# High-by-high attention scores as 64-row matmuls in both halves of the TensorE array, for two groups together

## The diff under test

Key tiles of odd number are now stored with their low part in rows 0 to 63 and their high part in rows 64 to 127. In slots that run layer 0, at every even group, four matmuls of 64 rows compute the high-by-high products of this group and the next: the even tiles in the upper half of the array, the odd ones in the lower half, alternating, each into a PSUM bank of its own. They wait until ScalarE has read the scores of the group just before, since both buffers are opened. Then, at each group, one 128-row matmul per tile adds both mixed products, and one the mask. The low-by-low product is left out there. In the slots that run layer 1 alone the three matmuls stay as they were.

```diff
-                                kk[:, i, :, 1, :], k_s[:, k, :].rearrange("p (h f) -> p h f", h=H), kk[:, i, :, 0, :], ALU.subtract
+                                kk[:, i, :, 1 - i, :], k_s[:, k, :].rearrange("p (h f) -> p h f", h=H), kk[:, i, :, i, :], ALU.subtract
...
-                            act.activation(kk[:, i, :, 0, :], k_s[:, k, :].rearrange("p (h f) -> p h f", h=H), ACT.Copy).then_inc(khi, 1)
+                            act.activation(kk[:, i, :, i, :], k_s[:, k, :].rearrange("p (h f) -> p h f", h=H), ACT.Copy).then_inc(khi, 1)
...
-                    def scores(A, i, g, anew, block):
-                        m = A * GROUPS + g
+                    def scores_high(A, i, g):
                         if g == 0:
                             pe.wait_ge(qT_ready, A + 1)
-                            if isinstance(A, int) and A == 0:
-                                pe.wait_ge(nm0_made, 4)
                         if g % 4 == 0:
                             pe.wait_ge(kT_in[g // 4], A * 16 + 16)
+                        need(pe, e_ready, A * GROUPS + g)
+                        for jt in range(2 * g, 2 * g + 4):
+                            t = jt % 2
+                            rows = slice(t * F, (t + 1) * F)
+                            dst = psS[jt // 2 % 2][:, t * IB : (t + 1) * IB]
+                            nc.tensor.matmul(dst, kT[rows, jt * P : (jt + 1) * P], qT[rows, i, t, :], start=True, stop=False)
+
+                    def scores(A, i, g, anew, block, paired):
+                        if paired and g % 2 == 0:
+                            scores_high(A, i, g)
+                        if not paired:
+                            if g % 4 == 0:
+                                pe.wait_ge(kT_in[g // 4], A * 16 + 16)
+                            need(pe, e_ready, A * GROUPS + g - 1)
+                        if g == 0 and isinstance(A, int) and A == 0:
+                            pe.wait_ge(nm0_made, 4)
                         if anew and g % 2 == 0:
                             pe.wait_ge(nmT_in[g // 2], block * 16)
-
-                        need(pe, e_ready, m - 1)
                         for t in range(2):
                             jt = 2 * g + t
                             dst = psS[g % 2][:, t * IB : (t + 1) * IB]
-                            for kind in range(2):
-                                nc.tensor.matmul(dst, kT[:, jt * P : (jt + 1) * P], qT[:, i, kind, :], start=(kind == 0), stop=False)
+                            if not paired:
+                                nc.tensor.matmul(dst, kT[:, jt * P : (jt + 1) * P], qT[:, i, t, :], start=True, stop=False)
+                            nc.tensor.matmul(dst, kT[:, jt * P : (jt + 1) * P], qT[:, i, 1 - t, :], start=False, stop=False)
                             last = nc.tensor.matmul(dst, maskI[:], nmT[:, jt, :], start=False, stop=True)
                         last.then_inc(s_ready, 1)
...
-                                scores(s.A, s.i, k + 2, s.masked_anew, s.ab)
+                                scores(s.A, s.i, k + 2, s.masked_anew, s.ab, s.gat)
                             if s.att_next and k + 2 >= GROUPS:
-                                scores(s.A + 1, 1 - s.i, k + 2 - GROUPS, s.next_masked_anew, s.ab + 1)
+                                scores(s.A + 1, 1 - s.i, k + 2 - GROUPS, s.next_masked_anew, s.ab + 1, s.gat)
```

## The program it belongs to

```python
def _L0_gnn_ref(h, adj, W, a):                       # graph attention, 8 heads of 64
    hp = jnp.einsum('nd,hdf->hnf', h, W)
    e = jax.nn.leaky_relu(f_src[:, :, None] + f_dst[:, None, :], ALPHA)
    att = jax.nn.softmax(jnp.where(adj[None] > 0, e, NEG_FILL), axis=-1)
    return jax.nn.elu(jnp.einsum('hij,hjf->hif', att, hp) ...)

def _L1_gnn_ref(x1, x2, v, adj):                     # masked attention, 8 heads of 64
    q = x1.reshape(n, HEAD_SIZE, -1).transpose(1, 0, 2) * SCALE
    k = x2.reshape(n, HEAD_SIZE, -1).transpose(1, 0, 2)
    scores = jnp.einsum('hnd,hmd->hnm', q, k)
    scores = jnp.where(adj > 0, scores, NEG_FILL)
    return jnp.einsum('hnm,hmd->hnd', jax.nn.softmax(scores, axis=-1), vv) ...

x = _layernorm(x + _L0_gnn_ref(x, adj, L0_gnn_W, L0_gnn_a))
x = _layernorm(x + _L1_gnn_ref(x, L1_gnn_x2, L1_gnn_v, adj))
```

## Baseline

| what | value |
|---|---|
| median of three runs | 3804.14 us |
| the profiled execution's own time | 3802.61 us |
| span of the profiled execution | 3800.1 us |
| PE busy | 3455.2 us (91%) |
| DVE busy | 3177.3 us (84%) |
| ACT busy | 2805.7 us (74%) |
| POOL busy | 1424.2 us (37%) |
| share of TensorE in the chain that ended last | 65% |
| of it the score matmuls, L972 and L973 | 19% and 9% |

### Its profile

The page is one execution under the profiler, slowest core; times in us unless marked ns, Lnnn a source line. Parts: engine busy times, 40 slices in busy tenths (PEclk is TensorE's granted clock), DMA queues, the critical chain, the costliest instruction groups (busy, mean ns, idle before and its releaser), DMA issues.

```text
span 3800.1 us, 155142 instructions
## 1 busy us (share of the span) xinstructions
PE 3455.2 (91%) x65968; PEld 2580.6 (68%) x65968; DVE 3177.3 (84%) x3799; ACT 2805.7 (74%) x3741; POOL 1424.2 (37%) x1045
## 2 busy tenths in 40 slices
PE   3565787899999999999999999999999999999998
PEld 2322776677777777777677777777677767776665
DVE  5566998888889898888988888989888898886655
ACT  3311887788888878888888887887888888886555
POOL 4321455333443344333543344334433354223100
PEclk8688898999999999999999999999999999999999
DMA  8845566444554455445544455445544554333221
GB/s 237 235 123 142 186 175 205 133 137 151 164 174 146 139 178 164 149 141 175 160 156 138 156 164 167 150 135 183 160 154 138 166 168 141 105 89 92 84 64 48
DMA packets 316468, 567.24 MB, mean 149 GB/s; under 512 B 27913, under 2 KB 137993, under 8 KB 315785
## 3 DMA queue, kind: packets, MB, share of 16 engines
q1 hardware_dynamic: 263552, 523.33, 44.2%
q10 hardware_dynamic: 49936, 25.56, 2.8%
q0 software_dynamic: 2304, 8.52, 0.8%
HBM read 452.98 MB, written 104.33 MB: 147 GB/s over the span
## 4 chain that ended last, share of the span: by engine, by line
PE 65%; ACT 8%; issue 8%; DVE 6%; POOL 2%; DMA 0%; ACTq 0%; DVEq 0%; POOLq 0%; SPq 0%
PE ps_all L989 19%; PE ps_all L972 19%; PE ps_all L1007 17%; PE ps_all L973 9%; ACT steps L1047 3%; DVE mpos L1152 3%; ACT E L1058 2%; DVE mneg L1158 2%; PE ps_all L939 1%; DVE strip_no L1170 1%; PE ps_all L951 1%; ACT qq L1095 1%; ACT X L1083 0%; DVE stats L1181 0%; POOL qq L869 0%
## 5 line engine op out<-in xcount | busy, mean ns | idle before, releaser
L1164 DVE TENSOR_TENSOR plo<-E 128x1024 f16<-128x1024 f32 x1024 | 1326.5, 1296 | 361.1 <-ACT E L1058 180.0
L1058 ACT ACTIVATE E<-ps_all,shift_h 128x1024 f32<-128x1024 f32 x1024 | 1140.0, 1114 | 572.3 <-PE ps_all L973 533.3
L1047 ACT ACTIVATE steps<-src_bc,dst_up 128x512 bf16<-128x512 f32 x2048 | 1349.6, 716 | 21.0 <-DMA src_bc<-src_scratch 11.9
L972 PE MATMUL ps_all<-qT,kT 128*128 128x512 f16 x4096 | 1225.8, 381 | 19.1 <-ACT E L1058 15.0
L1007 PE MATMUL ps_all<-vs,E 128*128 128x65 f16 x16384 | 898.1, 195 | 3.3 <-DVE plo L1164 3.3
L1152 DVE TENSOR_TENSOR mpos<-steps,adjT 128x1024 bf16<-128x1024 bf16 x1024 | 793.3, 775 | 101.0 <-ACT steps L1047 79.3
L1007 PE MATMUL ps_all<-vs,plo 128*128 128x65 f16 x8192 | 864.6, 192 | 0.0
L1158 DVE TENSOR_TENSOR mneg<-adjT,mpos 128x1024 bf16<-128x1024 bf16 x1024 | 851.6, 832 | 5.5
L1007 PEld LDWEIGHTS ps_all<-vs,E 128*128 128x128 bf16 x16384 | 811.4, 98 | 42.5 <-DVE plo L1164 5.6
L989 PEld LDWEIGHTS ps_all<-uw,mpos 128*128 128x128 bf16 x16384 | 631.7, 98 | 294.7 <-issue 42.7
L973 PE MATMUL ps_all<-nmT,maskI 128*128 128x512 bf16 x2048 | 780.3, 381 | 0.0
(11 more groups left out here) (105 smaller groups left out, 2070.3 us busy)
## 6 DMA issues: line engine op xcount, KB each, us to landing
uw<-uw_scratch SPq DMA_DIRECT2D x256, 520.0 KB, 3.9
vs<-v_scratch SPq DMA_DIRECT2D x256, 260.0 KB, 4.2
kT<-kT_scratch SPq DMA_DIRECT2D x256, 256.0 KB, 3.4
adj_s<-in_adj_dram SPq DMA_DIRECT2D x119, 512.0 KB, 5.5
adjT_scratch<-strip SPq DMA_DIRECT2D x118, 256.0 KB, 4.8
nmT_scratch<-strip_no SPq DMA_DIRECT2D x118, 256.0 KB, 4.9
adjT<-adjT_scratch SPq DMA_DIRECT2D x56, 512.0 KB, 5.6
nmT<-nmT_scratch SPq DMA_DIRECT2D x56, 512.0 KB, 5.7
```

Source lines behind the costliest of these rows:

```text
L972: nc.tensor.matmul(dst, kT[:, jt * P : (jt + 1) * P], qT[:, i, kind, :], start=(kind == 0), stop=False)
L1047: last = act.activation(steps[:, p % RING, t, :], src_bc[:, s.i, :], ACT.Relu, bias=dst_up[:, jt, s.gh : s.gh + 1], scale=STEP_UP)
L1058: act.activation(E[:, g % RING, :], psS[g % 2], ACT.Exp, bias=shift_h[:, s.i : s.i + 1], scale=SCALE).then_inc(e_ready, 1)
L1164: nc.vector.tensor_tensor(plo[:, g % 2, :], E[:, g % RING, :], Ehi[:, g % RING, :], ALU.subtract).then_inc(plo_done, 1)
```

## Timing with the edit

The kernel now needs 0.9% less time.

The change took 3770.69 us, the median of four runs (3765.59 to 3774.62), against 3805.09 us before on the same chip: a ratio of 0.991, 95% interval 0.9893 to 0.9927. That is 34 us less; 95 were forecast.

A forecast was written before the change was run, and what follows sets the result against it. TensorE was taken as the bound where both layers run. The halves' 0.217 us a step, cut by shape changes and VectorE to 0.11, gave 95 us over 864 steps: 3710 us, with a range of 3640 to 3840.

The forecast's parts named there:

- earlier wait for ScalarE: Before a pair's scores: the wait should mostly hide, the exponential ending 1.31 us after the scores' last start slot.
- Halves at work at once: In the score matmuls: two 64-row matmuls in opposite halves run at once, saving 0.217 us a step, 187 us over 864 steps.
- The price of changing shape: Between 128-row and 64-row matmuls: up to 0.16 us at each change, put at 0.08 us a step.
- VectorE as the floor: Where both layers run: VectorE needs 2.92 us a step and some more work, so steps hardly fall under 3.0 us.
- the forecast saving: Per step where both layers run: 0.11 us saved, to 3.10 us, 95 us over 864 steps.
- The 3.215 us a step: Where both layers run: the step time before the change, from 1000/311, with TensorE as the bound.

## Looking back

### Why the gain was right in sign and too large by almost three times

The forecast was 3710 us, 95 less; it came out 34 less, 3771. The sign and the range held, the sum didn't. The step that failed is that the new, earlier wait for ScalarE would mostly hide, in all 864 steps alike.

A block of 512 rows takes eight heads of 16 steps. Beside heads 6, 7 and 0 the engines also make the norms of a block's end and the queries and the shift of the exponentials for the next one; head 1 comes right behind these, and the change waits there, too. Heads 2 to 5 are called plain here. A head's time is the mean of five blocks in the trace.

**Halves at work at once: right.** Neighbouring 64-row matmuls in opposite halves start 0.003 us apart. With all four in one half the kernel took 3911 us, 140 more.

**The price of changing shape: about right.** It was put at 0.08 us a step, and 0.187 us a pair of steps was measured, 0.094 a step: 0.095 going in, 0.092 coming out. The Trainium skill, in "TensorEngine Tiling (Array Packing)", section "Tiling Modes", says that a change of mode drains the engine; the two distances of 0.09 us agree. With the two halves within one group, so with both changes in every step, the kernel took 3803 us: nothing gained.

**VectorE as the floor: not reached.** The forecast took a further 0.03 us a step off the gain because VectorE would hardly let a step fall under 3.0 us. In the plain heads TensorE stays busy all the time (0.01 us idle a head), and a head fell from 49.53 to 47.77 us, a step from 3.10 to 2.99. That saves 0.11 us a step, just the forecast saving, and this is partly luck: the changes of shape cost a little more than the forecast had, and VectorE's share did not come. The 3.215 us a step that the forecast started from is a mean over plain heads and the others, up to 58.7/16 = 3.67 us in head 6.

**That the earlier wait for ScalarE hides: wrong, and this is the main cause.** The forecast read the slack off one plain step, and for plain steps it is right: with the new order and wait but 128-row matmuls, heads 2 to 5 kept their 49.5 us. But it then multiplied the 0.11 us by all 864 steps, and four of a block's eight heads are not plain. There ScalarE's exponentials come late: behind its own scaling of the block's rows in head 6, where 2.5 us lie between the end of one exponential and the start of the next, and behind GpSimd's late shift in head 0. The change waits for one exponential more, so TensorE stood 86.5 us for exponentials before the new matmuls, where all scores before had waited 15.0. The new order and wait alone made the kernel 47 us slower (1.25%, interval 1.09 to 1.4%). Head 6 became 2.4 us slower and head 0 2.0 slower, instead of 1.76 faster; with ScalarE's scaling left out of both kernels, head 6 became 1.7 us faster by the change (55.7 to 54.1). Pairing in heads 2 to 5 alone gained 51 us (3751 us), 17 more than pairing everywhere; putting the wait four matmuls later gained 58 (3744).

**A second loss, which the forecast left out: the clock.** Around these long waits TensorE falls to half its clock for a while. The windows view of the change, the first line just after a wait of 4.35 us and the second just before it (granted clock third from the end):

```profile
2309.70:2312.60 2.90, 2.87 (x12) 0.92 (x13) 2.90 (x4) 1.97 (x4) 2.15 (x2) 0.50 0.32 102
2300.10:2305.20 5.10, 5.10 (x122) 4.16 (x120) 2.35 (x4) 1.05 (x2) 1.88 (x2) 1.00 0.32 120
```

It falls from 2.4 to 1.2 GHz, and a mixed matmul then starts 0.40 us before the mask instead of 0.22. While both layers run, the trace of the change has 20 stretches at half clock, each in or just behind a wait of TensorE, 17 of them a wait for exponentials; before there were 8. No run took the clock away by itself, so its share is read off the clock records.

The sum, over the part in which both layers run (from VectorE's first low part to that of the 55th head), can be made from two lines of the windows view, before and after (length, then busy time of TensorE):

```profile
676.10:3444.27 2768.17, 2696.91 (x54724) 2066.05 (x54725) 2462.71 (x2922) 2257.18 (x3023) 1089.34 (x776) 0.99 0.48 150
673.42:3412.56 2739.14, 2619.98 (x54726) 1978.49 (x54727) 2454.74 (x2923) 2272.17 (x3023) 1105.27 (x776) 0.98 0.48 152
```

The halves save 433 x 0.23 = 100 us. TensorE's idle time grows from 71 to 119 us, 48 more. What half clock took while it had matmuls under way grows from 16 to 41 us of full clock, 25 more. 100 - 48 - 25 = 27, and this part became 29 us shorter. In the run with the new order and wait but 128-row matmuls, whose work on TensorE is that of before, the same part became 48 us longer, where 36 us more idle and 16 more for the clock make 52. What makes ScalarE late in head 1 stays open; without the late shift 12 us of waits were still there.

### What to carry to other kernels

A gain per step holds for the stages whose bound was read; before it is multiplied, cut the steps into kinds (here plain heads and those at a block's seam), look for the bound of each kind, and see where a new, earlier wait would end last. Taking two pieces of work together to save a change of mode also means waiting for two buffers at once: do first what needs only the old wait, and put the new one as late as the order allows. That reordering alone raised the gain here from 34 to about 60 us.

### What the runs showed of the hardware

Two 64-row matmuls in opposite halves of the array, writing to different PSUM banks, start 0.003 us apart, and two in the same half 0.216, like two of 128 rows. A change between 64 and 128 rows costs 0.09 to 0.10 us each way, so that a pair of 64-row matmuls between two changes gains nothing against two of 128 rows (the kernel took 3803.09 against 3801.81 us) and four gain 0.23 us. A TensorE wait of 4.35 us was followed by a stretch at a granted clock of 0.50, in which matmuls of 512 columns start 0.40 to 0.43 us apart instead of 0.22, so that a wait costs more than its length.
